# Cross-attention and mixture of experts: moving loads, statistics and mask work of the prologue

**Profiler page.** How to read it: one execution, slowest core, us unless ns; L and a number is a source line. 1 busy time by engine, 2 the same in 40 slices (tenths; PEclk the granted TensorE clock), 3 DMA queues, 4 the chain that set the end, 5 groups by cost and what they waited for, 6 DMA issues and landing times. The chain is left out here.

```text
span 806.8 us, 15085 instructions
## 1 busy us (share of the span) xinstructions
PE 718.2 (89%) x4914; PEld 628.7 (78%) x4914; DVE 514.3 (64%) x1705; ACT 396.8 (49%) x817; POOL 330.0 (41%) x223
## 2 busy tenths in 40 slices
PE   3859999999999999999999999535989998899994
PEld 1556987987987987987977989424989997889993
DVE  2876666567567567557657544345678667887663
ACT  1444754754655655655645655015264445654431
POOL 0734715555455465465465450210323332133323
PEclk9869999999999999999999999856999999999997
DMA  8999500010010010000000006202244226642221
GB/s 282 347 335 335 161 15 0 15 41 1 14 41 3 13 40 15 2 26 15 8 21 14 14 15 221 89 32 79 40 131 143 39 46 188 193 100 38 45 47 13
DMA packets 54237, 64.93 MB, mean 80 GB/s; under 512 B 4224, under 2 KB 50464, under 8 KB 54048
## 3 DMA queue, kind: packets, MB, share of 16 engines
q1 hardware_dynamic: 36912, 39.93, 16.1%
q0 software_dynamic: 7296, 8.47, 6.1%
q10 hardware_dynamic: 9968, 15.76, 5.7%
HBM read 34.12 MB, written 31.07 MB: 81 GB/s over the span
## 5 line engine op out<-in xcount | busy, mean ns | idle before, releaser
L1339 POOL TENSOR_TENSOR bmask<-tb,negm_b 128x1024 f32<-128x1024 f32 x64 | 149.8, 2368 | 5.8 <-DVE nmin L951 5.6
L1636 POOL DMA_INDIRECT out_y<-eo,tok x40 | 70.1, 1752 | 189.9 <-DVE eo L1589 183.8
L716 ACT ACTIVATE tp<-tp,nmin 128x256 f32<-128x256 f32 x256 | 113.0, 503 | 49.8 <-DVE nmin L951 49.8
L480 PEld LDWEIGHTS bank<-V,PT 128*128 128x128 f32 x1024 | 123.7, 192 | 7.5 <-issue 7.1
L480 PE MATMUL bank<-V,PT 128*128 128x65 f32 x1024 | 127.6, 272 | 0.4 <-ACT PT L724 0.3
L1494 PE MATMUL bank<-W2hl,hh 128*128 128x512 f32 x304 | 112.6, 410 | 9.9 <-DVE hl L1574 9.9
L1554 ACT ACTIVATE h<-bank,b1p 128x256 f32<-128x256 f32 x152 | 70.9, 474 | 101.8 <-PE bank L1483 101.8
L724 ACT ACTIVATE PT<-bank 128x512 f32<-128x512 f32 x128 | 73.6, 590 | 53.7 <-PE bank L470 53.7
L951 DVE CUSTOM_DVE_ANT_0 tp<-bank,bmask 128x256 f32<-128x256 f32 x256 | 93.4, 419 | 9.7 <-PE bank L459 7.2
L1347 POOL TENSOR_TENSOR qhl<-qr,qhl 128x512 fp32r<-128x512 f32 x32 | 40.7, 1273 | 133.2 <-ACT qhl L698 133.2
L1483 PE MATMUL bank<-xh,W1h 128*128 128x256 f32 x304 | 86.6, 285 | 2.6 <-DVE xl L1566 1.5
(11 more groups left out here) (175 smaller groups left out, 1287.5 us busy)
## 6 DMA issues: line engine op xcount, KB each, us to landing
xs_dram<-pad SPq DMA_DIRECT2D x8, 2340.0 KB, 20.6
tb<-in_we ACTq DMA_DIRECT2D x6, 1024.0 KB, 6.8
bmask<-in_we ACTq DMA_DIRECT2D x6, 1024.0 KB, 6.2
xs<-xs_dram SPq DMA_DIRECT2D x20, 260.0 KB, 2.7
tb<-sym_dram ACTq DMA_DIRECT2D x1, 3072.0 KB, 20.9
cb<-in_ctx SPq DMA_DIRECT2D x8, 256.0 KB, 4.3
out_y<-x SPq DMA_DIRECT2D x8, 256.0 KB, 2.2
tb<-in_we SPq DMA_DIRECT2D x2, 1024.0 KB, 10.0
```

The costliest lines, as they stand in the source:

```text
L480: last = pe.matmul(PV[hp][:, j * (D + 1):(j + 1) * (D + 1)], PT[:, u, j * P:(j + 1) * P], V[:, p, kc, g, :], start=kc == 0 and j == 0, sto ...
L716: act.activation(tp[:, g % 2, j, :], tp[:, g % 2, j, :], ACT.Exp, bias=nmin[:, g % 2, j:j + 1], scale=-1.0).then_inc(ex, 1)
L1339: last = pool.tensor_tensor(bmask[:, g % 2, :, qt, :], tb[:, heads, shift:shift + N][:, :, ::-1], negm_b[:, p, :].unsqueeze(1).broadcast_t ...
L1636: pool.indirect_dma_start(out=out_rows, out_offset=bass.IndirectOffsetOnAxis(ap=tok[:, s:s + 1], axis=0), in_=eo[:, s, :], in_offset=None, ...
```

**Starting point.**

| what | value |
|---|---|
| time, median of 3 | 814.8 us (814.63 to 814.97) |
| profiled execution, its own time | 808.76 us |
| its span | 806.8 us |
| PE busy | 718.2 us (89%) |
| DVE busy | 514.3 us (64%) |
| ACT busy | 396.8 us (49%) |
| POOL busy | 330.0 us (41%) |
| granted TensorE clock, mean | 0.952 |

**Task.**

```python
# B=8 batches, M=256 query rows, N=256 context rows, model width 256, 16 heads, 4 KV heads, head width 64
x = x + xattn(layernorm(x), ctx, Wq, Wk, Wv, Wo, rel_pos_bias, mask)
x = x + ffn(layernorm(x))              # 8 experts, top 2, hidden width 1024

def xattn(q, kv, ...):
    Q, K, V = rope(q @ Wq), rope(kv @ Wk), kv @ Wv
    scores = Q @ K.T * D ** -0.5 + rel_pos_bias[:, abs(i - j)]
    scores = where(mask, scores, -1e9)
    return softmax(scores) @ V @ Wo    # four query heads share one KV head
```

**Modification.** Batch 1's rows are loaded by a transfer of their own behind `Wq`, and their statistics, scale and normalisation run on VectorE right after batch 0's. The rows of batches 2 to 7, and every load behind them, wait on SyncE until the table `tb` has landed. The statistics of those twelve tiles move into batch 0's window, in places where later windows have other work. ScalarE copies out the transposed inputs before it waits for the mask and makes the mask row. GpSimd makes the first two `bmask` tiles between the parts of the queries and keys; the semaphore `bm` counts tiles of 128 rows instead of pairs.

```diff
@@ -170,6 +170,7 @@
             "ld_x", "ld_c0", "ld_c1", "ld_const", "ld_wkv", "ld_wq", "ld_late")]
         ld_b1, ld_b2, silu_set = sem("ld_b1"), sem("ld_b2"), sem("silu_set")
         ld_xr, ld_rope, ld_mask = sem("ld_xr"), sem("ld_rope"), sem("ld_mask")
+        ld_x1 = sem("ld_x1")
         ld_ctx = [ld_c0, ld_c1]
         ld_b, ld_sym, st_sym, ld_tb = sem("ld_b"), sem("ld_sym"), sem("st_sym"), sem("ld_tb")
         full = [sem(f"full{k}") for k in range(TURNING)]
@@ -314,12 +315,14 @@
                 sp.dma_start(consts[:], t["consts"]).then_inc(ld_const, 16)
                 sp.dma_start(cb[:, 0], c_v[0]).then_inc(ld_ctx[0], 16)
                 sp.dma_start(wq[:], t["Wq"].rearrange("(c p) n -> p c n", p=P)).then_inc(ld_wq, 16)
+                sp.dma_start(xa[:, TT:2 * TT], x_v[:, TT:2 * TT]).then_inc(ld_x1, 16)
                 sp.dma_start(rope[:], t["rope"]).then_inc(ld_rope, 16)
                 sp.dma_start(wkv[:, :, 0:HKV * D], t["Wk"].rearrange("(c p) n -> p c n", p=P)).then_inc(ld_wkv, 16)
                 sp.dma_start(wkv[:, :, HKV * D:], t["Wv"].rearrange("(c p) n -> p c n", p=P)).then_inc(ld_wkv, 16)
                 sp.dma_start(mu8[:], t["mask_cols"]).then_inc(ld_mask, 16)
                 sp.dma_start(mrow8[:], t["mask"].rearrange("b n -> (b n)").partition_broadcast(P)).then_inc(ld_mask, 16)
-                sp.dma_start(xa[:, TT:], x_v[:, TT:]).then_inc(ld_xr, 16)
+                sp.wait_ge(ld_tb, 16)
+                sp.dma_start(xa[:, 2 * TT:], x_v[:, 2 * TT:]).then_inc(ld_xr, 16)
                 sp.dma_start(cb[:, 1], c_v[1]).then_inc(ld_ctx[1], 16)
                 for dst, src in (
                     (wo[:], t["Wo"].rearrange("(c p) n -> p c n", p=P)),
@@ -359,7 +362,7 @@
                 for b in range(B):
                     body(b, b % 2, b > 0, b < B - 3)
 
-                sp.wait_ge(bm, HKV * B)
+                sp.wait_ge(bm, TT * HKV * B)
                 sp.dma_start(b1[:], t["be1"]).then_inc(ld_b1, 16)
                 sp.dma_start(b2, t["be2"].partition_broadcast(P)).then_inc(ld_b2, 16)
                 load_w1(sp, 0)
@@ -759,10 +762,10 @@
                 act.wait_ge(st_sym, 16)
                 shifted = bass.AP(sym_dram.tensor, 0, [[1, P], [2 * N, H], [1, N + P]])
                 act.dma_start(tb[:], shifted).then_inc(ld_tb, 16)
+                pro = Prologue()
+                inputs_out(pro)
                 act.wait_ge(ld_mask, 32)
                 mask_of(0, 0)
-                pro = Prologue()
-                inputs_out(pro)
                 for tt in range(TT):
                     q_high(pro, 0, 2 * tt)
                     q_high(pro, 0, 2 * tt + 1)
@@ -940,7 +943,7 @@
 
                 def score_tiles(b, g, heads=range(GROUPS)):
 
-                    dve.wait_ge(bm, 4 * b + g + 1)
+                    dve.wait_ge(bm, TT * (4 * b + g + 1))
                     if above_zero(16 * b + 4 * (g - 2) + 4):
                         dve.wait_ge(pv, 16 * b + 4 * (g - 2) + 4)
                     for i in heads:
@@ -1112,6 +1115,11 @@
 
                 def scale_and_shift(tiles):
 
+                    spread_of(tiles)
+                    shift_of(tiles)
+
+                def spread_of(tiles):
+
                     for i in tiles:
                         last = dve.bn_aggr(mv[:, i, :], st[:, i, :])
                     last.then_inc(dstep, 1)
@@ -1119,6 +1127,10 @@
                     at = slice(tiles[0], tiles[-1] + 1)
                     dve.tensor_scalar(nwt[:, 0, at], mv[:, at, 1], EPS, None, ALU.add).then_inc(dstep, 1)
                     dve.wait_ge(dstep, steps.next())
+
+                def shift_of(tiles):
+
+                    at = slice(tiles[0], tiles[-1] + 1)
                     rsqrt(rstd[:, at], nwt[:, 0, at], nwt[:, 1, at])
                     dve.scalar_tensor_tensor(out=nmr[:, at], in0=mv[:, at, 0], scalar=-1.0, in1=rstd[:, at],
                                              op0=ALU.mult, op1=ALU.mult).then_inc(dstep, 1)
@@ -1134,6 +1146,11 @@
                 normalise(0)
                 dve.wait_ge(ld_const, 16)
                 dve.tensor_copy(identr[:], ident[:]).then_inc(identr_ready, 1)
+                dve.wait_ge(ld_x1, 16)
+                gather_stats(range(TT, 2 * TT))
+                scale_and_shift(range(TT, 2 * TT))
+                dve.wait_ge(*result(Prologue(), "XT")[2])
+                normalise(1)
                 dve.wait_ge(ld_rope, 16)
                 pro = Prologue()
                 rotate_q(pro, 0, 0)
@@ -1150,11 +1167,7 @@
                 rotate_kv(pro, 0, 0, 1)
                 for k in range(4):
                     kt_out(pro, k)
-                dve.wait_ge(ld_xr, 16)
-                gather_stats(range(TT, B * TT))
                 score_tiles(0, 0)
-                scale_and_shift(range(TT, B * TT))
-                normalise(1)
                 dve.wait_ge(ld_late, 16 * 5)
                 dve.tensor_scalar(rb1h[:], rb1[:], 0.5, None, ALU.mult).then_inc(half_ready, 1)
 
@@ -1184,6 +1197,9 @@
                     if c:
                         seed()
                         closer(0)
+                    else:
+                        dve.wait_ge(ld_xr, 16)
+                        gather_stats(range(2 * TT, 4 * TT))
                     if a:
                         rotate_q(win, b + 1, 3)
                     if c:
@@ -1196,6 +1212,8 @@
                     score_tiles(b, 3, range(0, 2))
                     if c:
                         normal_rows(b - 1)
+                    else:
+                        gather_stats(range(4 * TT, 6 * TT))
                     score_tiles(b, 3, range(2, 3))
                     if a:
                         kt_out(win, 0)
@@ -1204,6 +1222,8 @@
                         kt_out(win, 1)
                     if c:
                         router_silu(win, b - 1)
+                    else:
+                        gather_stats(range(6 * TT, B * TT))
                     if a:
                         kt_out(win, 2)
                         kt_out(win, 3)
@@ -1213,8 +1233,12 @@
                         score_tiles(b + 1, 0, first)
                     if c:
                         choose(win, b - 1)
+                    else:
+                        spread_of(range(2 * TT, B * TT))
                     if a:
                         score_tiles(b + 1, 0, rest)
+                    if not c:
+                        shift_of(range(2 * TT, B * TT))
                     if b + 2 < B:
                         normalise(b + 2)
                     if c:
@@ -1330,16 +1354,17 @@
 
             @block.gpsimd
             def _(pool):
-                def bias_and_mask(nb, p, g):
-
-                    heads = slice(GROUPS * g, GROUPS * (g + 1))
+                def bias_tile(p, g, qt):
+
+                    heads, shift = slice(GROUPS * g, GROUPS * (g + 1)), qt * P
+                    pool.tensor_tensor(
+                        bmask[:, g % 2, :, qt, :], tb[:, heads, shift:shift + N][:, :, ::-1],
+                        negm_b[:, p, :].unsqueeze(1).broadcast_to([P, GROUPS, N]), ALU.add).then_inc(bm, 1)
+
+                def bias_and_mask(p, g):
+
                     for qt in range(TT):
-
-                        shift = qt * P
-                        last = pool.tensor_tensor(
-                            bmask[:, g % 2, :, qt, :], tb[:, heads, shift:shift + N][:, :, ::-1],
-                            negm_b[:, p, :].unsqueeze(1).broadcast_to([P, GROUPS, N]), ALU.add)
-                    last.then_inc(bm, 1)
+                        bias_tile(p, g, qt)
 
                 def q_low(nb, k):
                     pool.wait_ge(q_hi, 4 * nb + k + 1)
@@ -1377,21 +1402,22 @@
                     q_low(0, 2 * tt)
                     q_low(0, 2 * tt + 1)
                     k_low(0, tt)
-                pool.wait_ge(ld_tb, 16)
-                pool.wait_ge(nm_ready, 1)
-                for g in range(2):
-                    bias_and_mask(0, 0, g)
+                    if tt == 0:
+                        pool.wait_ge(ld_tb, 16)
+                        pool.wait_ge(nm_ready, 1)
+                    bias_tile(0, 0, tt)
+                bias_and_mask(0, 1)
 
                 def body(b, p, c, a):
                     for g in range(HKV):
 
                         pool.wait_ge(ttr, 32 * b + 8 * g + 8)
                         if g < 2:
-                            bias_and_mask(b, p, g + 2)
+                            bias_and_mask(p, g + 2)
                         elif a:
                             if g == 2:
                                 pool.wait_ge(nm_ready, b + 2)
-                            bias_and_mask(b + 1, 1 - p, g - 2)
+                            bias_and_mask(1 - p, g - 2)
                         if g < 2 and a:
                             q_low(b + 1, 2 * g)
                             q_low(b + 1, 2 * g + 1)
```

**Forecast.** Before TensorE becomes the limit, a chain through the other engines bounds the start: 41.1 - 33.5 + 8.5 = about 16 us, of which 10 to 11 us are kept, giving 804.3 us, range 799.5 to 809.5.

**After the run.** Run time went down by 0.68%.

The kernel after takes 806.74 us (median of 20 runs, 801.63 to 812.80), the kernel before 812.73 us in the same comparison (20 runs, 807.03 to 815.32). The ratio is 0.9932, with a 95% interval of 0.9910 to 0.9954: 5.5 us faster, between 3.7 and 7.3. The profiled execution of the kernel after took 812.27 us at a mean granted clock of 0.944, that of before 808.76 us at 0.952, so the two traces are compared by when an instruction starts and not by their spans; what a lead is worth in time is read from the medians.

What follows compares the result with a forecast made beforehand.

Steps and rivals of the forecast that it cites:

- the lead that batch 0's window gains: Prologue and batch 0: 41.1 - 33.5 + 8.5 = about 16 us, putting batch 1's transposes near 37.
- The mask wait is taken out of the chain, about 4.4 us: Prologue: ScalarE no longer waits for the mask row before copying batch 0's transposed rows, about 4.4 us.
- The first scores near 33.5 us, bounded by keys and queries: Batch 0: with the statistics no longer ahead, first scores come near 33.5 us instead of 41.1.
- The 8.5 us of chain and normalisation between batch 0's first and second score tiles go: Batch 0: batch 1's normalisation fits under the first projections, so 8.5 us from 43.9 to 52.4 go.
- The table lands earlier: Prologue loads: 1,792 KB of rows no longer share the additive table's 20.9 us; otherwise GpSimd would wait.
- Batch 2's context comes no earlier, near 92 to 94, and TensorE waits some 5 us: Batch 1's window: context load queued behind padding stores; TensorE wants it at 88 and stands some 5 us.
- The statistics of the other twelve tiles end about then too: Batch 0's window: statistics and rsqrt of the other twelve tiles end about when batch 2's context lands, 92 to 94.
- 10 to 11 of 16 us are kept: Whole kernel: of the 16 us forecast as lead, 10 to 11 us stay.
- The way to slower, 818 us: Table still near 28.6, loads and padding 10 us later, context 2 and late normalisation after 104; slower: chance 0.02.

**Why the prediction came out as it did.**

The time, 806.7 us, lies within the range of 799.5 to 809.5 around 804.3, and the direction is right; the gain of 5.5 us (3.7 to 7.3) is about half of the 10.5 that was forecast. That the time lies only 2.4 us above the forecast is partly luck: the forecast was reckoned from 814.8 us, and the kernel before took 812.7 in the comparison. Two terms were too large, the lead that batch 0's window gains (16 us forecast, 10.3 measured) and the part of it that is kept.

**The main cause of the measured outcome.** Batch 0's window starts 10.3 us earlier (its first transposes for batch 1 at 42.26 instead of 52.55 us), and about half of that is lost where batch 1's window starts: TensorE, done 11.9 us ahead of the kernel before, waits 2.58 us for batch 2's normalised rows and 2.00 us for batch 2's context, and runs behind these waits at 0.50 and 0.84 of its full clock. At the output projection that follows, 5.0 us of lead are left, and 5.5 were measured. A run with both waits taken away (the context's load issued ahead of the padding stores, batch 2's two tiles normalised early) kept a lead of 13.3 us there and was 14.1 us faster than the kernel before (ratio 0.9826, 0.9793 to 0.9859). About 1.4 us of that lead came from further ahead, where the additive table's transfer took 13.7 us instead of 15.8. So it was these waits, with the clock behind them, that held the gain down.

**No single part was shown to carry the gain.** With VectorE's part alone undone the kernel still gained 3.8 us, with the mask order alone undone 6.4, with the wait for the table alone taken out 4.1; the intervals of all three overlap that of the change. With VectorE's part undone TensorE came to batch 1's window 8 us later than with the whole change and waited for nothing there; with the mask order undone it came 1 us later and waited 2.59 us instead of 4.58. GpSimd's new order was not undone alone.

Point by point:

- *The mask wait is taken out of the chain, about 4.4 us.* The copy of the transposed inputs moved from 15.03 to 10.35 us, 4.7 as forecast. But the first rotation moved only from 19.35 to 16.16, since VectorE was normalising batch 1 until then. With the mask order undone batch 1's transposes came at 43.19 us, 0.9 later than in the kernel after and 2.3 later than in a kernel with the change's order and an equally fast table, and the time was 806.3 us. The step was right about the wait and wrong about its worth.
- *The first scores near 33.5 us, bounded by keys and queries.* This is the term of the sum that failed most: VectorE took them up at 37.33. Beside the 1.5 us at the rotation, TensorE stood 1.73 us before the scores until the last of the late loads (output and router weights, router biases) had landed, and these loads had been put behind the table by the same change; some 0.6 us stays open. So the lead at batch 1's transposes, put at 16 us, lost 3.8 here and 2.0 at the next term, and was 10.3. How long the late loads are waited for depends on the table's transfer: where it took 13.7 us instead of 15.8, the wait was 0.52 us and the lead 11.7.
- *The 8.5 us of chain and normalisation between batch 0's first and second score tiles go.* On VectorE they went: it began the second set at 41.60, 0.9 us after the end of the first, instead of 8.5. At batch 1's transposes 6.5 of them arrived: from the first score tile to these transposes it took 4.9 us instead of 11.5, as TensorE, in its fixed order, now makes the second set's scores (from 40.73) just ahead of them.
- *The table lands earlier.* It did, at 24.0 instead of 28.6. With the wait for the table taken out of SyncE's queue it came at 30, GpSimd stood 6.59 us for it, and the time was the same within the intervals (ratios 0.9949 and 0.9932).
- *Batch 2's context comes no earlier, near 92 to 94, and TensorE waits some 5 us.* The mechanism was right: TensorE did wait for the load behind the padding stores. That the two waits made 4.6 us, near the forecast, is luck: TensorE came at 91.79 instead of 88, only 2.00 us were for the context and the first 2.58 for the rows, and the context came at 97.1: the gap that the wait for the table leaves in the transfers, 20 to 26 us at 0.48, 0.12 and 0.20 of capacity, costs 4.4 us by these shares, and the load's issue moved from 84.15 to 88.60.
- *The statistics of the other twelve tiles end about then too.* Right: their normalisation started at 93.49, after two small operations of the chain had been held 2.35 and 2.29 us while GpSimd made mask tiles. The Trainium skill, SBUF — State Buffer, section Terms, says of the port pair that VectorE and GpSimd share that it is held "for the full instruction" and that the loser "fully blocks"; the trace agrees: the two end with GpSimd's two tiles, and such operations on 12 numbers take 0.17 us otherwise.
- *10 to 11 of 16 us are kept.* This step failed: 5.0 of 10.3 us were kept. What it left out is the clock: it is 0.50 and 0.84 in the ten microseconds from 95, where the kernel before has 1.00, and the lead shrinks from 7.1 us at the context transposes to 5.0 at the output projection. With the context's load issued ahead of the padding stores the clock was 0.68 and 1.00 there, and the time 802.0 us. The Trainium skill, TensorE: Matmul & The Clock Gate, section What's actually happening, puts it as "the default state is throttled, and activity releases the throttle"; the trace of the kernel after agrees, half speed right after the idle time. Not every such wait had this effect: in the run without the wait for the table, 2.58 us of idle time left the clock at 1.00.
- *The way to slower, 818 us.* It needed the additive table at 28.6 and every load behind it 10 us later. Neither happened: the padding began at 31.40 instead of 28.73.

**What to carry to other kernels.**

A lead that a prologue gains is worth what is left of it at the next place where an engine with a fixed order of work waits for something that did not move; find that place (a load behind a long store, a late chain on another engine) and move it along, or the lead stands there. Here moving one load ahead of the padding stores was worth 4.7 us between the medians, nearly as much as the whole change, and removing both waits brought 14.1 us instead of 5.5. When loads are held back behind another, look which early wait counts the last of them, and count the hole that the wait itself leaves in a full queue.

**What had not been expected of the hardware.**

- A wait of TensorE can cost more than its length: waits of 2.58 and 2.00 us were followed by 2.1 us of lead lost at a lower granted clock. Single waits of 2.59 us, with the context's load ahead of the padding and with the mask order undone, were followed by 0.50 of the clock within a microsecond and by 1.5 us of lead lost in either kernel; but with the wait for the table taken out a wait of 2.58 us left it at 1.00. What decides between the two no run here shows. In the kernel with both waits away the clock was 1.00 throughout these stretches.
- The granted clock also fell where TensorE had not idled: in the trace of the kernel after it was 0.66 from 155 to 160 us and 0.77 from 215 to 220, with TensorE busy 5.00 of 5.00 us in each; the trace with VectorE's part undone has 1.00 in both. What releases these falls no run here shows.
- The table's transfer took between 13.5 and 15.8 us in the profiles of the kernels that hold the other loads back for it, and in the kernel after its last 4 us ran at 174 and 45 GB/s, where full queues moved 362. Why the end of it is so slow stays open.
